# Second attention without mask matmuls, its subtraction on GpSimd, and the last stage's rounding in two parts with 512 columns in PSUM

## The chip, the cores and the metric

The kernel runs on one core of one Trainium2 chip. The metric is the device time of one execution in microseconds (us); lower is better. PE is TensorE, ACT ScalarE, DVE VectorE, POOL GpSimd, SP the engine that issues the DMAs here.

## The reference

Four layers are applied to x (4 x 1024 rows of 256 columns, so 32 tiles of 128 rows), each as x = x + f(layernorm(x)):

```
x = x + attention0(ln(x), ctx, masks)      # 16 heads of 64, 77 keys
x = x + ffn0(ln(x))                        # dense + shared + 6 routed low-rank experts, best 2
x = x + attention1(ln(x), ctx, mask)       # 16 heads of 16, 77 keys
x = x + ffn1(ln(x))

attention1: scores = (q k^T) / 4;  scores = scores + where(mask == 0, -1e9, scores)
            softmax over the 77 keys, times v, times Wo, plus bo
ffn1:       gate, up = Q(x) Q(w_gate)^T, Q(x) Q(w_up)^T     # 256 -> 704 each
            y = Q(silu(gate) * up) Q(w_down)^T              # 704 -> 256
Q(x):       in blocks of 16 columns: scale = max|x| / 6, x / scale rounded to
            {0, .5, 1, 1.5, 2, 3, 4, 6} with its sign, times scale
```

## The kernel before

The whole x stays in SBUF as `X` (32 tiles of 128 rows). Four stages run one after the other, each in a block of its own with one program per engine; inside a stage the tiles are a software pipeline whose order is written out by hand in a function `step` per engine, and engines meet only in semaphores (`wait_ge`, `then_inc`). Matmuls in which precision matters use operands split in a high and a low part: `split_product` (L120 to L122) issues high x high, high x low, low x high.

**Second attention** (`attention_c`, some 480 to 741 us of the profiled execution). In step t PE issues the scores of tile t (four split products over three banks, 462, 462 and 308 columns; after each bank one bf16 matmul, L1456, that adds the mask through an identity), the transposes of tile t+1, those of the output of tile t-2, the transposes of the probabilities of tile t-1 (`probs`), the queries of t+1, the products with the values of t-1 and the output product of t-2. DVE takes the maxima of the scores out of PSUM (L1619, L1622), subtracts them into `c_sc` (L1630), makes the low part of the queries (L1608), and does the rest of the softmax's division, the residual and the statistics for the next layer norm. ACT copies transposes out of PSUM, adds the query bias, and takes the exponential (L1560). POOL adds the output bias (L1412), and before and behind the loop it takes a power for the layer norms (`root`, L189); `shifts` (L1314) on DVE waits for the second of these, and ACT's `layernorm` (L1322) for `shifts`.

**Last stage** (some 741 to 1000 us). In step i one round of Q works on one row block of 960 columns: 704 of the hidden values of tile i-1 and 256 of the normalised input of tile i+4. Q's chain goes over four engines: DVE block maxima (L1332), scale and reciprocals (L1337 to L1341); POOL `divided` (L1348, `q_v`); ACT `enlarged` (L1354, `q_big` = |v| times 2^22); DVE `rounded`, two instructions (L1361, L1366, `q_grid`); POOL `rescaled` (L1376, `q_out`). Beside it PE transposes the quantised rows (L1787, L1806), does gate and up (18 matmuls into `d_ps_g`) and down (18 matmuls of 256 columns into `d_ps_y`, in six chunks of hidden rows of which the last has 64 rows); ACT copies and does silu (L1847); DVE does silu times up (`product`, L1746), the low parts (`low_x` L1724, `low_h` L1732 and L1735) and the residual (L1740). The order of DVE's step i is `rounded(i-2)`, `product(i-1)`, `low_x(i)`, `scales(i)`, `low_h(i-4)`, `residual(i-5)`; POOL's is `rescaled(i-2)`, `divided(i)`. `scales` waits before L1337 for `rescaled(i-2)`, which still reads the scale buffer that L1337 writes:

```
            dve.wait_ge(amax_done, n)
            if has(i - 2):
                dve.wait_ge(q_done, count(i - 2))
            nc.vector.tensor_scalar(s, m, 1.0 / 6.0, 1e-12, ALU.mult, ALU.max).then_inc(scale_done, 1)
```

Of the kernel before, what the change touches and what calls it, by code (L numbers as in the profile page):

```python
# [22 lines left out]
FP32 = mybir.dt.float32  # L23
# [5 lines left out]
ALU = mybir.AluOpType  # L29
# [25 lines left out]
FROWS = [min(P, F - c * P) for c in range(FC)]  # L55
# [23 lines left out]
def chunk_heads(c):  # L79

    return P * c // NK, (P * c + KROWS[c] - 1) // NK

# [46 lines left out]
def build(nc, d, out):  # L129
# [15 lines left out]
    with top:  # L145
# [638 lines left out]
        with ExitStack() as tmp:  # L784
# [48 lines left out]
            moves += [([dn[:, r, c * P:c * P + FROWS[c]] for r in range(DC)], [w[0:FROWS[c], c, :] for w in wd])  # L833
# [28 lines left out]
            with nc.Block() as block:  # L862
                @block.sync
                def _(sp):
# [18 lines left out]
                    sp.wait_ge(ld_vb, 16 * len(places))  # L883
# [257 lines left out]
                def _(dve):  # L1141
# [137 lines left out]
        qin, v, big, qout = (pair("q_" + n, W) for n in ("in", "v", "big", "out"))  # L1279
# [3 lines left out]
        rstd_done = folds["d"][2]  # L1283
        shift_done, xn_ready, xT_done, xT_out, xT_low, gu_done, silu_done, h_done = (
# [40 lines left out]
        def scales(dve, i, u):  # L1325
# [3 lines left out]
            if valid(i + AHEAD):  # L1329
                dve.wait_ge(xn_ready, i + AHEAD + 1)  # L1330
            m, s, r = (span(i, b[:]) for b in (amax, scale[u], inv[u]))
            nc.vector.tensor_reduce(m, blocks(span(i, qin[u][:])), AX.X, ALU.max, apply_absolute_value=True  # L1332
                                    ).then_inc(amax_done, 1)
            dve.wait_ge(amax_done, n)
# [16 lines left out]
        def enlarged(act, i, u):  # L1351
# [4 lines left out]
        def rounded(dve, i, u):  # L1356


            a, b = span(i, v[u][:]), span(i, big[u][:])
            dve.wait_ge(big_done, count(i))  # L1360
            nc.vector.scalar_tensor_tensor(out=a, in0=b, scalar=1.5 * ROUND, in1=a, op0=ALU.max, op1=ALU.add  # L1361
                                           ).then_inc(sum_done, 1)
# [3 lines left out]
            nc.vector.scalar_tensor_tensor(out=span(i, grid[:]), in0=b, scalar=1.5 * ROUND, in1=a, op0=ALU.max,  # L1366
                                           op1=ALU.subtract, reverse1=True).then_inc(grid_done, 1)
# [557 lines left out]
```

## Time and profile before

| | |
|---|---|
| median of 3 runs | 1004.41 us (1000.39 to 1004.53) |
| the profiled execution: own time, span | 1002.45 us, 1000.6 us |
| busy share of the span: PE, DVE, ACT, POOL | 92%, 79%, 54%, 36% |
| weight loads of PE (beside its matmuls) | 84% |
| mean granted TensorE clock | 0.964 of full |

The own time is what the runs are compared by; the span is from the first to the last instruction, and 1.85 us lie around it. The ends of matmuls are modelled, so a PE that is shown as always busy can still wait a little. A DVE instruction is shown starting some 0.08 us before the one ahead of it ends when it does not wait, so spacing is read from start to start.

### The profile page before, as it was taken

Reading aid. Unit: us, or ns where it says so; the run is one execution under the profiler, and the core shown is the slowest. Engines: PE = TensorE matmul, PEld = TensorE weight load, DVE = VectorE, ACT = ScalarE, POOL = GpSimd, SP = SyncE. Lnnn points to the kernel's source line nnn. Section 1 sums busy time; section 2 is a strip of 40 time slices with the busy share of each in tenths; the row PEclk is TensorE's granted clock in tenths of the full one; section 3 lists DMA queues with packets and bytes.
Section 4 is the critical chain, followed back from the end, with each engine's and each line's share of the span. In section 5 each row is a group of like instructions: output and inputs, shape, how many; then the busy total and the mean of one; then the engine's idle time right before and its main releaser. Section 6 shows DMA issues by size and latency. Waiting matters only on the chain. (4 is left out here: it accounts for less than half of the span.)

```text
span 1000.6 us, 19860 instructions
## 1 busy us (share of the span) xinstructions
PE 922.0 (92%) x6150; PEld 836.1 (84%) x6150; DVE 786.5 (79%) x1577; ACT 544.8 (54%) x1861; POOL 361.3 (36%) x307
## 2 busy tenths in 40 slices
PE   7899999999999877768799999999966999999997
PEld 5789999999999866646599999999955888888886
DVE  3787787786777559999677777776778999999985
ACT  3688788887788522233355555555543444444432
POOL 4344343442233337584210001000044445545442
PEclk9999999999999979888799999999979999999999
DMA  9300100100000040001000000000000000000000
GB/s 292 114 2 1 26 2 1 27 1 1 2 1 2 1 160 0 0 2 11 1 0 0 0 0 0 0 0 0 1 1 0 12 21 16 16 21 16 22 17 32
DMA packets 30051, 20.57 MB, mean 21 GB/s; under 512 B 15036, under 2 KB 28716, under 8 KB 29996
## 3 DMA queue, kind: packets, MB, share of 16 engines
q1 hardware_dynamic: 29996, 19.89, 6.7%
q8 instruction: 28, 0.46, 0.2%
q14 instruction: 27, 0.22, 0.1%
HBM read 15.37 MB, written 4.19 MB: 20 GB/s over the span
## 5 line engine op out<-in xcount | busy, mean ns | idle before, releaser
L592 ACT ACTIVATE sx<-sx,mn 128x77 f32<-128x77 f32 x512 | 176.5, 353 | 14.6 <-DVE mn L709 14.6
L403 POOL TENSOR_TENSOR sx<-sx,rs 128x1232 f32<-128x1232 f32 x32 | 72.1, 2253 | 114.7 <-DVE rs L716 114.7
L592 ACT ACTIVATION_READ_ACCUMULATOR sx<-sx,mn 128x1 f32 x512 | 99.4, 194 | 0.0
L1412 POOL TENSOR_TENSOR X<-X,crow 128x256 f32 (+1 forms) x32 | 23.4, 733 | 204.9 <-DVE xn L193 204.9
L1376 POOL TENSOR_TENSOR q_out<-q_grid,q_scale 128x960 f32<-128x960 f32 (+2 forms) x37 | 59.4, 1606 | 82.9 <-DVE q_grid L1366 73.2
L120 PE MATMUL d_ps_g<-wgu_high,xqT_high 128*128 128x512 f32 (+1 forms) x192 | 77.0, 401 | 11.8 <-DVE xqT_low L1724 11.8
L519 PE MATMUL a_ps_y<-VO_high,pT_high 128*128 128x256 f32 x320 | 82.8, 298 | 0.4 <-ACT pT_high L582 0.4
L1348 POOL TENSOR_TENSOR q_v<-q_in,q_inv 128x960 f32<-128x960 f32 (+2 forms) x37 | 61.5, 1663 | 54.4 <-DVE q_inv L1341 54.4
L519 PE MATMUL a_ps_y<-VO_low,pT_high 128*128 128x256 f32 x320 | 78.6, 284 | 0.0
L1483 PE MATMUL c_ps_o<-VB,c_pT 128*128 (+4 forms) x640 | 74.2, 272 | 0.0
L1483 PEld LDWEIGHTS c_ps_o<-VB,c_pT 128*128 128x128 f32 (+1 forms) x640 | 74.0, 192 | 0.0
L121 PE MATMUL d_ps_g<-wgu_low,xqT_high 128*128 128x512 f32 (+1 forms) x192 | 73.5, 383 | 0.0
L122 PE MATMUL d_ps_g<-wgu_high,xqT_low 128*128 128x512 f32 (+1 forms) x192 | 73.5, 383 | 0.0
L1528 ACT ACTIVATE c_xnT<-c_ps_x 128x256 f32<-128x256 f32 x32 | 12.3, 384 | 110.4 <-PE c_ps_x L1431 110.4
L120 PE MATMUL a_ps_s<-M_high,xnT_high 128*128 128x462 f32 (+1 forms) x192 | 70.0, 365 | 1.1 <-DVE VO_low L650 1.1
L1847 ACT ACTIVATE sg<-d_ps_g 128x704 f32<-128x704 f32 x32 | 24.3, 760 | 83.0 <-PE d_ps_g L122 83.0
L122 PE MATMUL a_ps_s<-M_high,xnT_low 128*128 128x462 f32 (+1 forms) x192 | 67.2, 350 | 0.0
L121 PE MATMUL a_ps_s<-M_low,xnT_high 128*128 128x462 f32 (+1 forms) x192 | 67.0, 349 | 0.0
L519 PEld LDWEIGHTS a_ps_y<-VO_high,pT_high 128*128 128x128 f32 x320 | 61.5, 192 | 1.4 <-DVE X L721 0.5
L582 ACT ACTIVATE pT_high<-a_ps_p 128x512 fp32r<-128x512 f32 (+2 forms) x128 | 45.0, 437 | 31.5 <-PE a_ps_p L503 31.0
L519 PEld LDWEIGHTS a_ps_y<-VO_low,pT_high 128*128 128x128 f32 x320 | 61.6, 192 | 0.4
L120 PE MATMUL d_ps_y<-wd_high,hqT_high 128*128 128x256 f32 x192 | 60.4, 314 | 0.6 <-DVE X L1740 0.6
(224 smaller groups left out, 2847.5 us busy)
## 6 DMA issues: line engine op xcount, KB each, us to landing
X<-in_x SPq DMA_DIRECT2D x4, 1024.0 KB, 9.4
out<-X SPq DMA_DIRECT2D x32, 128.0 KB, 1.7
wnat<-in_ffn_gu SPq DMA_DIRECT2D x1, 1408.0 KB, 8.1
mask<-in_mask_a SPq DMA_DIRECT2D x4, 308.0 KB, 6.0
mask<-in_mask_c SPq DMA_DIRECT2D x4, 308.0 KB, 6.6
X<-in_L_WkT SPq DMA_DIRECT2D x2, 512.0 KB, 5.2
X<-in_L_WvT SPq DMA_DIRECT2D x2, 512.0 KB, 9.9
Wq<-in_L_Wq SPq DMA_DIRECT2D x1, 1024.0 KB, 9.0
```

Of the source, the lines that this page charges most:

```text
L120: nc.tensor.matmul(out, lh, rh, start=first, stop=False, **kw)
L121: nc.tensor.matmul(out, lh, rl, start=False, stop=False, **kw)
L122: return nc.tensor.matmul(out, ll, rh, start=False, stop=last, **kw)
L403: nc.gpsimd.tensor_tensor(by_head(sx[:, t % 2, :]), by_head(sx[:, t % 2, :]), rs[:].unsqueeze(2).to_broadcast([P, H, NK]), ALU.mult).then_ ...
L519: mm = nc.tensor.matmul(ps_y[:, 0:D], left[0:KROWS[c], c, :], right[0:KROWS[c], c, slot, :], start=(part == 0 and c == 0 and n == 0), stop ...
L582: op = nc.scalar.activation(high, ps, ACT.Copy)
L592: op = nc.scalar.activation(s, s, ACT.Exp, bias=mn[:, k:k + 1], scale=-1.0, accum_out=sm[:, k:k + 1])
L1348: nc.gpsimd.tensor_tensor(blocks(span(i, v[u][:])), blocks(span(i, qin[u][:])), spread(span(i, inv[u][:])), ALU.mult).then_inc(v_done, 1)
L1376: nc.gpsimd.tensor_tensor(blocks(span(i, qout[u][:])), blocks(span(i, grid[:])), spread(span(i, scale[u][:])), ALU.mult).then_inc(q_done, 1)
L1412: nc.gpsimd.tensor_tensor(X[:, t, :], X[:, t, :], crow[:], ALU.add).then_inc(bias_in, 1)
L1483: mm = nc.tensor.matmul(ps_o[:, h0 * VW:(h1 + 1) * VW], pT[0:KROWS[c], c, :], VB[0:KROWS[c], c, b, 0:(h1 + 1 - h0) * VW], start=(c == 0), ...
L1847: nc.scalar.activation(sg[:], gate, ACT.Silu).then_inc(silu_done, 1)
```

## The change

Second attention: the mask matmuls go; DVE reads the scores with one instruction per bank that negates them and subtracts the mask (`masked_scores`), takes one minimum per head from SBUF (`minima`), and POOL subtracts it (`subtract`, 1232 columns); ACT's exponential then works in place. The query bias is added straight into the high part, the low part is made from PSUM, and the factor 1/4 goes into the weights beforehand. The statistics of the second half of the tiles are taken one step later, and `root` of the last stage stands behind POOL's last `subtract`.

Last stage: of the 960 enlarged values ACT writes the first 512 to a PSUM bank (`ps_b`) and the rest to SBUF, and DVE's two rounding instructions become four. The hidden rows are cut as 64 + 5 x 128, and the chunk of 64 stands twice in the rows that PE transposes (ACT copies it, `repeated`), against a weight chunk that holds the high part in one half and the low part in the other (one more DMA makes it); so down has 17 matmuls, all of 128 rows. DVE's step becomes `rounded(i-2)`, maxima of i, `low_h(i-4)`, reciprocals of i, `product(i)`, `low_x(i+1)`, `residual(i-5)`; PE's down is one step later, behind the transposes.

```diff
-                    sp.wait_ge(ld_vb, 16 * len(places))
+                    sp.wait_ge(low_done, NGU + 1)
+                    sp.dma_start(wd[0][HALF:P, 0, :].bitcast(FP32), wd[1][0:HALF, 0, :].bitcast(FP32)).then_inc(ld_vb, 16)
+                    sp.wait_ge(ld_vb, 16 * (len(places) + 1))
...
-                    nc.vector.tensor_scalar(factor[:], any_c[:], 1.0, None, ALU.add)
+                    nc.vector.tensor_scalar(factor[:], any_c[:], 1.0, -1.0, ALU.add, ALU.mult)
...
+                    nc.vector.tensor_scalar(WT["q"][:], WT["q"][:], DH1 ** -0.5, None, ALU.mult)
...
-            nc.scalar.activation(span(i, big[u][:]), span(i, v[u][:]), ACT.Abs, scale=ROUND).then_inc(big_done, 1)
+            op = nc.scalar.activation(big_far(i, u), far(i, v[u][:]), ACT.Abs, scale=ROUND)
+            if valid(i - 1):
+                if valid(i - 2):
+                    act.wait_ge(near_done, i - 1)
+                op = nc.scalar.activation(ps_b[:], v[u][:, 0:NEAR], ACT.Abs, scale=ROUND)
+            op.then_inc(big_done, 1)
...
+            parts = [(big_far(i, u), far(i, v[u][:]), far(i, grid[:]))]
+            if valid(i - 1):
+                parts.insert(0, (ps_b[:], v[u][:, 0:NEAR], grid[:, 0:NEAR]))
+            for b, a, g in parts:
+                op = nc.vector.scalar_tensor_tensor(out=a, in0=b, scalar=1.5 * ROUND, in1=a, op0=ALU.max, op1=ALU.add)
...
+            for n, (b, a, g) in enumerate(parts):
+                op = nc.vector.scalar_tensor_tensor(out=g, in0=b, scalar=1.5 * ROUND, in1=a, op0=ALU.max,
+                                                    op1=ALU.subtract, reverse1=True)
+                if n + 1 < len(parts):
+                    op.then_inc(near_done, 1)
+            op.then_inc(grid_done, 1)
...
+        def repeated(act, i, u):
+
+            act.wait_ge(q_done, count(i))
+            nc.scalar.activation(qout[u][:, 0:HALF], qout[u][:, HALF:P], ACT.Copy).then_inc(twice_done, 1)
...
-                        for t in range(2):
-                            bias(t)
+                        def subtract(t, u):
+                            pool.wait_ge(min_done, t + 1)
+                            nc.gpsimd.tensor_tensor(by_head(sx[:, u, :]), by_head(sx[:, u, :]),
+                                                    mn[:].unsqueeze(2).to_broadcast([P, H, NK]), ALU.subtract).then_inc(sub_done, 1)
...
+                        for t in range(-2, 2):
+                            step(t, t % 2)
                         root(pool, folds["c"], 1, REST_C)
-                        with pool.Fori(2, T) as t:
-                            bias(t)
+                        with pool.Fori(1, T // 2 - 1) as k:
+                            for u in range(2):
+                                step(2 * k + u, u)
+                        for t in range(T - 2, T):
+                            step(t, t % 2)
                         root(pool, folds["d"], 0, MOST)
...
-                                mm = nc.tensor.matmul(by_head(bank_cols(ps_s, h0, h1)), identb[:],
-                                                      bias_c[:, t, :].unsqueeze(1).to_broadcast([P, h1 - h0, NK]),
-                                                      start=False, stop=True, skip_group_check=True)
...
+                                nc.vector.scalar_tensor_tensor(out=by_head(sx[:, u, h0 * NK:h1 * NK]), in0=by_head(bank_cols(ps_s, h0, h1)),
+                                                               scalar=-1.0, in1=bias_c[:, t, :].unsqueeze(1).to_broadcast([P, h1 - h0, NK]),
+                                                               op0=ALU.mult, op1=ALU.subtract).then_inc(masked, 1)
...
+                            nc.vector.tensor_reduce(mn[:], by_head(sx[:, u, :]), AX.X, ALU.min).then_inc(min_done, 1)
...
                         if has(i - 2):
-                            rounded(dve, i - 2, u)
-                        if valid(i - 1):
-                            product(i - 1, u)
-                        if valid(i):
-                            low_x(i)
+                            rounded(dve, i - 2, u, ps_b)
                         if has(i):
-                            scales(dve, i, u)
+                            block_maxima(dve, i, u)
                         if valid(i - 4):
                             low_h(i - 4, u)
+                        if has(i):
+                            reciprocals(dve, i, u)
+                        if valid(i):
+                            product(i, u)
+                        if valid(i + 1):
+                            low_x(i + 1)
                         if valid(i - 5):
                             residual(i - 5)
...
-                        for c in range(FC):
-                            mm = split_product(nc, ps_y[:, 0:D], [h[0:FROWS[c], c, :] for h in hqT[u]],
-                                               [w[0:FROWS[c], c, :] for w in wd], c == 0, c == FC - 1)
+                        for n, h in enumerate(hqT[u]):
+                            nc.tensor.matmul(ps_y[:, 0:D], h[:, 0, :], wd[0][:, 0, :], start=(n == 0), stop=False)
+                        for c in range(1, FC):
+                            mm = split_product(nc, ps_y[:, 0:D], [h[:, c, :] for h in hqT[u]], [w[:, c, :] for w in wd],
+                                               False, c == FC - 1)
...
+                        if valid(i - 5) and (not ending or i == T):
+                            down(i - 5, 1 - u)
...
+                        if valid(i - 3):
+                            repeated(act, i - 2, u)
```

## Rows read from the trace of the kernel before

**Rows 1.** Windows: us, busy (x instructions) of PE PEld DVE ACT POOL, clock, DMA

```profile
502.00:718.00 216.00, 216.00 (x1759) 203.44 (x1758) 156.48 (x336) 118.86 (x280) 20.52 (x28) 1.00 0.00 0
789.00:955.00 166.00, 166.00 (x989) 143.05 (x989) 161.78 (x251) 73.33 (x134) 83.38 (x46) 1.00 0.05 18
```

**Rows 2.** Timeline, PE, two steps of the second attention: start us, us, instruction

```profile
639.71 0.38 PE L1456 MATMUL c_ps_s<-bias_c,identb 128*128 x1
...
640.00 0.27 PE L121 MATMUL c_ps_s<-KB_low,c_qT_high 128*128 x1
640.11 0.28 PE L122 MATMUL c_ps_s<-KB_high,c_qT_low 128*128 x1
...
641.34 0.31 PE L1456 MATMUL c_ps_s<-bias_c,identb 128*128 x1
641.49 0.38 PE L1431 MATMUL c_ps_x<-ident,xn 128*128 128x128 f32 x2
...
725.04 0.37 PE L1456 MATMUL c_ps_s<-bias_c,identb 128*128 128x462 bf16 x1
```

**Rows 3.** Waits, 789 to 955 us: us in total, times, longest

```profile
PEld d_ps_g L120 <- DVE xqT_low L1724: 2.4, 11, 0.2
```

**Rows 4.** Timeline, DVE, one step of the last stage and the next but one's start

```profile
852.51 1.64 DVE L1361 SCALAR_TENSOR_TENSOR q_v<-q_big,q_v 128x960 f32<-128x960 f32 x1
854.18 1.16 DVE L1366 SCALAR_TENSOR_TENSOR q_grid<-q_big,q_v 128x960 f32<-128x960 f32 x1
855.26 0.88 DVE L1746 TENSOR_TENSOR q_in<-d_ps_g,sg 128x704 f32<-128x704 f32 x1
...
856.39 1.14 DVE L1332 TENSOR_REDUCE q_amax<-q_in 128x60 f32<-128x960 f32 x1
857.57 0.19 DVE L1337 TENSOR_SCALAR q_scale<-q_amax 128x60 f32<-128x60 f32 x1
...
858.55 0.82 DVE L1732 TENSOR_TENSOR hqT_low<-d_ps_h,hqT_high 128x640 fp32r<-128x640 f32 x1
...
867.25 1.64 DVE L1361 SCALAR_TENSOR_TENSOR q_v<-q_big,q_v 128x960 f32<-128x960 f32 x1
```

**Rows 5.** Timeline, POOL, the same step of the last stage

```profile
851.31 1.83 POOL L1348 TENSOR_TENSOR q_v<-q_in,q_inv 128x960 f32<-128x960 f32 x1 [1.22 <-DVE q_inv L1341]
855.58 1.83 POOL L1376 TENSOR_TENSOR q_out<-q_grid,q_scale 128x960 f32<-128x960 f32 x1 [2.44 <-DVE q_grid L1366]
```

**Rows 6.** Groups by shape, whole span: x count, busy us, mean ns, idle before

```profile
L403 POOL TENSOR_TENSOR sx<-sx,rs 128x1232 f32<-128x1232 f32 x32 | 72.1, 2253 | 114.7 <-DVE rs L716 114.7
...
L1560 ACT ACTIVATE c_ex<-c_sc,factor 128x1232 f32<-128x1232 f32 x32 | 42.1, 1315 | 0.5 <-DVE c_sc L1630 0.5
...
L697 DVE SCALAR_TENSOR_TENSOR sx<-a_ps_s,bias_a 128x462 f32<-128x462 f32 x64 | 40.3, 630 | 3.1 <-PE a_ps_s L122 2.9
```

**Rows 7.** Timeline, POOL, DVE and PE, start of the last stage

```profile
742.39 0.62 POOL L1376 TENSOR_TENSOR q_out<-q_grid,q_scale 128x256 f32<-128x256 f32 x1 [1.63 <-DVE q_grid L1366]
743.12 0.17 DVE L1337 TENSOR_SCALAR q_scale<-q_amax 128x16 f32<-128x16 f32 x1 [0.48 <-POOL q_out L1376]
...
746.19 0.79 PE L120 MATMUL d_ps_g<-wgu_high,xqT_high 128*128 128x512 f32 x1 [4.10 <-DVE xqT_low L1724]
```

**Rows 8.** Timeline, POOL and ACT, end of the second attention

```profile
726.67 4.18 POOL L189 TENSOR_TENSOR rstd<-var,power 128x24 f32<-128x24 f32 x1 [8.70 <-DVE var L183]
...
732.58 0.59 ACT L1322 ACTIVATE q_in<-X,shift,rstd 128x256 f32<-128x256 f32 x1
```

**Rows 9.** Timeline, POOL, start of the second attention

```profile
493.78 2.92 POOL L189 TENSOR_TENSOR rstd<-var,power 128x16 f32<-128x16 f32 x1 [10.19 <-DVE var L183]
```

**Rows 10.** Timeline, PE, end of one down product of the last stage

```profile
965.23 0.28 PE L122 MATMUL d_ps_y<-wd_high,hqT_low 128*128 128x256 f32 x1
...
965.99 0.88 PE L1806 MATMUL d_ps_h<-ident,q_out 128*128 128x128 f32 x6
```

**Rows 11.** DMA issues of the page: KB each, median us from issue to landing

```profile
out<-X SPq DMA_DIRECT2D x32, 128.0 KB, 1.7
```

More of the change, by code:

```diff
@@ L54 @@
 FC = -(-F // P)
-FROWS = [min(P, F - c * P) for c in range(FC)]
+HALF = F - (FC - 1) * P
+assert 2 * HALF == P
 GU = 2 * F // P
@@ L81, in chunk_heads, with hidden_rows @@
     return P * c // NK, (P * c + KROWS[c] - 1) // NK
+def hidden_rows(c):
+    return slice(0, HALF) if c == 0 else slice(HALF + (c - 1) * P, HALF + c * P)
 def bank_cols(ps, h0, h1):
@@ L832, in build @@
             NGU = len(moves)
-            moves += [([dn[:, r, c * P:c * P + FROWS[c]] for r in range(DC)], [w[0:FROWS[c], c, :] for w in wd])
+            moves += [([dn[:, r, hidden_rows(c)] for r in range(DC)], [w[0:HALF if c == 0 else P, c, :] for w in wd])
                       for c in range(FC)]
@@ L1278, in build @@
         pair = lambda name, n: [place(held_c, f"{name}{u}", [P, n]) for u in range(2)]
-        qin, v, big, qout = (pair("q_" + n, W) for n in ("in", "v", "big", "out"))
+        NEAR = BANK
+        qin, v = (pair("q_" + n, W) for n in ("in", "v"))
+        rest = pair("q_big", W - NEAR)
+        qout = pair("q_out", HALF + W)
         scale, inv = (pair("q_" + n, W // BLK) for n in ("scale", "inv"))
@@ L1330, in scales, with reciprocals @@
                 dve.wait_ge(xn_ready, i + AHEAD + 1)
-            m, s, r = (span(i, b[:]) for b in (amax, scale[u], inv[u]))
+            m = span(i, amax[:])
             nc.vector.tensor_reduce(m, blocks(span(i, qin[u][:])), AX.X, ALU.max, apply_absolute_value=True
                                     ).then_inc(amax_done, 1)
+        def reciprocals(dve, i, u):
+            n = count(i)
+            m, s, r = (span(i, b[:]) for b in (amax, scale[u], inv[u]))
             dve.wait_ge(amax_done, n)
@@ L1405, in attention_c, with steps @@
                 PG = [(0, 4), (4, 8), (8, KC)]
+                def steps(eng, step):
+                    for t in range(-1, 2):
+                        step(t, t % 2)
+                    with eng.Fori(1, T // 2 - 1) as k:
+                        for u in range(2):
+                            step(2 * k + u, u)
+                    for t in range(T - 2, T + 2):
+                        step(t, t % 2)
                 with nc.Block() as block:
@@ L1501, in out_product, with step @@
                             mm.then_inc(y_done, 1)
-                        def step(t):
+                        def step(t, u):
                             if valid(t):
@@ L1518, in step @@
                                 out_product(t - 2)
-                        pipeline(pe, step, -1, 2, T - 2, T + 2)
+                        steps(pe, step)
                     @block.scalar
@@ L1591, in step @@
                                 layernorm(act, 3, 1)
-                        pipeline(act, step, -1, 2, T - 2, T + 2)
+                        steps(act, step)
                     @block.vector
@@ L1686, in _ @@
                         dve.wait_ge(rstd_done, 1)
-                        pipeline(dve, step, -2, EARLY - 1, T - 2, T + 2)
+                        for t in range(-2, EARLY):
+                            step(t, t % 2)
+                        with dve.Fori(EARLY // 2, T // 2 - 1) as k:
+                            for u in range(2):
+                                step(2 * k + u, u)
+                        for t in range(T - 2, T + 2):
+                            step(t, t % 2)
         attention_c()
@@ L1699, in build @@
             ps_y = bank(tmp, "d_ps_y")
+            ps_b = bank(tmp, "d_ps_b")
             gate, upper = ps_g[:, 0:F], ps_g[:, F:2 * F]
-            FULL = sum(r == P for r in FROWS)
             FIRST, LO, HI, LAST = -1, BEHIND + 1, T - BEHIND - 1, T + BEHIND
```

161 lines of the change are left out of this document (79 added, 82 removed).

## The prediction

> **What bounds the kernel now.** I read the busy windows first, to see which engine fills each stage the change touches. In the second attention PE is busy in all 216 us of its steady part and DVE in 156; in the last stage PE is busy throughout and DVE in 161.8 of 166; the clock is 1.00, its upper level of 2.4 GHz, in both [rows 1]. So the attention is bound by PE alone, and a matmul that goes there is worth its length; in the last stage two engines are full and both must shrink. The timeline of PE gives the attention's step: the same mask matmul stands at 639.71 and, 11 tiles later, at 725.04, so a step is 85.33 / 11 = 7.76 us [rows 2]. For the last stage I asked the waits who follows whom: PE waits for DVE's `low_x`, 2.4 us in 11 of some 22 steps, about 0.1 a step [rows 3]. The timeline of DVE shows why: two steps are 867.25 - 852.51 = 14.74, so 7.37 a step, and one instruction follows the other without a gap [rows 4]. DVE bounds this stage and PE is 0.1 behind, at 7.26. The reader should also see the first rounding instruction: 1.64 us where the second, of the same size, takes 1.16 [rows 4]. POOL's `divided` runs from 851.31 to 853.14, and the instruction ends 1.01 after that [rows 5]: it stood until POOL was done. Both read two operands from SBUF; the instructions with one operand in PSUM show no such stretch.
>
> **Second attention, what goes.** Three mask matmuls a tile. The first: from 639.71 to the next but one's start at 640.00 are 0.29, of which the 154-column matmul between has 0.11 (640.00 to 640.11), so 0.18; the second has the same 462 columns, 0.18 again; the last, before the transposes, 641.49 - 641.34 = 0.15 [rows 2]. That is 0.51 a tile, and 31 steps x 0.51 = 15.8 us. Below, nothing is on PE's way if another chain takes over; above, the cold steps at the start give a little more.
>
> **What could take over.** The softmax chain is longer now, since POOL enters it. From the end of the first three matmuls (639.71) the scores end 1.78 later, 1.27 without the masks [rows 2]. Then, with rows for the same shapes: the last masked bank at most 0.63; two instructions of 256 columns before the minima, 0.3 each (one of 704 and one of 256 columns take 856.39 - 855.26 = 1.13 together [rows 4]); minima of 1232 columns, 1.43 (1.14 for 960 [rows 4], 272 more at 1.07 ns); POOL's subtraction 2.25, the same tile size as its multiplication in the first attention; the exponential 1.32 [rows 6]. With five signals of 0.11 (742.39 + 0.62 to 743.12 [rows 7]) that is 8.05. PE asks for the result in the next step, four transposes of some 0.11 behind the scores: 1.27 + 0.44 + 7.25 = 8.96. About 0.9 is left, less what DVE waits for ACT ahead of the minima, some 0.3. So I take the full 0.51. DVE's own sum stays near 5.8 of 7.25 and ACT loses an instruction; both are covered by PE.
>
> **What is added at its ends.** `root` for the last stage now stands behind POOL's last subtraction, and DVE's `shifts` waits for it; behind `shifts` on DVE stand a residual and `low_out`, for which PE's output product waits, and behind `layernorm` on ACT stand the copies of the last probabilities. Before, `root` began at 726.67, when its input was ready, and `layernorm` ran at 732.58 [rows 8]. After: from 726.67 three masked banks (1.6), `low_out` (0.3), minima (1.43), subtraction (2.25), then `root` (4.18) and three signals (0.3): 736.7, so 4.2 late, and the rest of the stage with it. At the start the statistics of the second half come one step later, so DVE's fifth normalisation waits for a `root` of 2.92 [rows 9]; between 0 and 2.9 lost, I take 2, since the step before it is short by the gain. Sum of the attention: -15.8 + 4.2 + 2.0 = -9.6.
>
> **Last stage, start.** `low_x(0)` moves from step 0 to step -1, ahead of the fold of statistics. The reciprocals of step -1 begin at 743.12; with 0.66 for them and 0.4 for `low_x`, gate and up start near 744.3 where they started at 746.19 [rows 7]: -1.9.
>
> **Last stage, DVE's step.** The maxima now follow the rounding directly, and the reciprocals must wait for POOL's `rescaled` of the same step; before, `product` and `low_x` lay between and hid it. From the row at 855.26, the first start behind the rounding: POOL starts at 855.58 and ends at 857.41, 2.15 later [rows 4, 5]; with a signal, reciprocals at 2.26. Maxima (1.06) and the merged `low_h` (0.87) lie under that. Then reciprocals 857.57 to 858.55, 0.98; `product` and `low_x` 1.13; residual 0.33; rounding: 960 columns take 1.08 as one instruction (854.18 to 855.26) and 1.13 as two, so twice 1.13 and a signal, 2.36 [rows 4]. Sum 7.06 against 7.37: -0.31 a step, in 22 steps -6.8. The stall behind POOL is gone in this sum: `divided` starts at about 3.3 and ends at 5.2; the part with both operands in SBUF starts after 2.26 + 0.98 + 1.13 + 0.33 + 0.6 = 5.3.
>
> The trace does not show rounding from PSUM. The nearest rows are `product`, 704 columns from PSUM in 0.88, and the first attention's 462 columns from PSUM in 0.63 [rows 4, 6]: 1.03 ns a column, so 1.14 at 960, where SBUF alone took 1.16. Bounds: no more than SBUF, or 0.63 / 462 per column, 0.70 for 512 instead of 0.61, twice, 0.18 a step. I take no more, since the line through both rows is the nearer.
>
> The Trainium skill (VectorE: DVE Perf Modes, The TRN2 errata) charges a Vector instruction 120 cycles from PSUM against 58 from SBUF. By the rows the sum stays at 7.06; by the page, estimated, two instructions cost 0.065 more each, the step is 7.19, and the whole 2.9 us later.
>
> **Other engines there.** PE loses one matmul and the change to 64 rows: from 965.23 to the next transposes at 965.99 one full and three narrow matmuls take 0.76 [rows 10]; two full ones at 0.19 or less replace them, at least 0.38 less, so 6.88 at most. That is the floor of the step: at most -0.49, 10.8 us. In the last four tiles, where DVE has 704 columns only, PE bounds and gains 4 x 0.38 = 1.5. ACT gets one more write, one copy and less in `hidden`; it is busy 73 of 166 [rows 1]. Its write to the single PSUM bank waits for DVE's third rounding instruction; behind it stand silu and the copies, which are wanted over 1.5 later. The copy `repeated` waits for POOL's end at 2.15 and is wanted by PE near 3.6. Costed at nothing, covered by that; without cover 0.3 a step. The added DMA of 64 KB follows the others well before the block ends, under DVE's adds; uncovered it costs a landing, 1.7 [rows 11]. The extra scaling of weights lies in a DVE wait, else 0.6 once. The last chain to the end I take as even, within 1.
>
> **Sum.** -9.6 - 1.9 - 6.8 - 1.5 = -19.8. From the profiled execution's own 1002.45 this gives 982.65, so 983; that execution lies 2 under the median of the runs.
>
> **The rivals.** (1) The last stage's step stays at 7.37, the wait for `rescaled` eating what the stall gives back. For: the chain rounding, POOL, reciprocals is now a loop, and 0.3 more in it is enough. Against: its parts are all rows. 982.65 + 6.8 = 989.5. (2) The loop is shorter than I add it up and PE's floor holds, and the start costs nothing: -4.0 - 2.0, 976.7. For: part of the gain at POOL is signals. Against: the wait for the buffer scale is certain. (3) Operands from PSUM cost more, the 0.13 to 0.18 a step of the bounds: 985.5 to 986.6; speaking for it is only the steeper reading of one row. (4) Other side: POOL's subtraction bounds the attention. Each microsecond beyond the 0.6 to 0.9 of slack is paid in 31 steps; 19.8 / 31 = 0.64, so from 2.25 + 0.75 + 0.64 = 3.64 us on the change loses. At 4.0, 994 + 19 = 1013. For: POOL's reads can be held up by DVE as DVE's were by POOL. Against: in that stretch DVE's instructions have one operand in PSUM. (5) A smaller form of that, 3.4 to 3.6, leaves the time as it was, about 1000.
>
> **How the numbers follow.** Forecast 0.42 (979 to 987); rivals (1) 0.17, (2) 0.18, (3) 0.10, (4) 0.07, (5) 0.06. The likeliest is 983. The range reaches to (1) and (2) with 4 us each, the start's and the middle matmul's uncertainty: 973 to 993; outside are (4), (5) and tails of 0.03 to 0.04 each side. A change of 0.5%, 5 us, is what a measurement here can tell. Faster, under 997.4, hold the forecast and (1) to (3): 0.87; same 0.06; slower 0.07.
>
> **What would show it.** Right: attention steps of 7.25 without mask matmuls, PE never waiting for the exponential; POOL's `root` some 6 later in the last attention step and DVE idle before `shift`; in the last stage DVE waiting some 0.3 for `q_out` before L1337's successor, no rounding part over 0.7, steps near 7.06. Wrong: waits of PE on the exponential, subtractions over 3 us, or rounding parts that still end with POOL.

## The result and the profile after

The changed kernel takes 979.69 us (median of 4 runs, 977.98 to 980.69), the one before 1003.29 in the same comparison; the ratio is 0.977, 95% interval 0.975 to 0.979. The forecast was 983, range 973 to 993. The profiled executions took 980.60 and 1002.45: -21.85, where the forecast's terms sum to -19.8. The total is near; the terms are not all so: misses of opposite sign cancelled, which was luck.

Start marks on PE cut both executions into the same stretches: the first score matmul of tiles 0, 5 and 31 of the second attention, and the first gate and up matmul of tiles 0, 6, 26 and 31 of the last stage. Each number is a difference of two starts in PE's timeline (the last to the end of the span).

| stretch, us | before | after | difference |
|---|---|---|---|
| up to the scores of tile 0 | 482.51 | 483.58 | +1.07 |
| attention, scores 0 to 5 | 40.24 | 38.03 | -2.21 |
| attention, scores 5 to 31 (26 steps) | 201.64 (7.755 a step) | 186.76 (7.183) | -14.88 |
| its end, scores 31 to gate and up 0 | 21.80 | 26.63 | **+4.83** |
| last stage, gate and up 0 to 6 | 43.95 | 41.49 | -2.46 |
| last stage, 6 to 26 (20 steps) | 147.40 (7.370) | 141.53 (7.076) | -5.87 |
| last stage, 26 to 31 | 36.28 | 33.91 | -2.37 |
| from there to the end | 26.77 | 26.95 | +0.18 |

The first line is stages that the change does not run in: in the profiles of the kernels below this mark lay between 480.1 and 488.0, so nothing is made of it. The steady lines, the end of the attention and the last five steps repeat from profile to profile within 0.1 wherever the code in them is the same (the end with the unread matmuls of experiment 2 is the exception); they are the measure in what follows. The two stretches in which the clock changes level (scores 0 to 5, gate and up 0 to 6) repeat less well: scores 0 to 5 take 38.0 in most profiles of kernels with the change's code there, at a granted clock of 0.93, but 40.2 and 40.4 in two (experiments 10 and 12), at 0.85. So the -2.21 of the table, read at 0.89 before and 0.93 after, is not the change alone.

Windows of the changed kernel over four stretches, the end of the attention in two parts (columns as in [rows 1]):

```profile
521.61:708.37 186.76, 186.76 (x1562) 184.96 (x1561) 146.18 (x312) 103.47 (x235) 77.03 (x52) 1.00 0.00 0
708.37:714.56 6.19, 5.61 (x45) 5.07 (x44) 5.07 (x15) 3.10 (x6) 0.76 (x1) 1.00 0.00 0
714.56:735.00 20.44, 13.19 (x57) 11.35 (x56) 10.54 (x35) 7.38 (x16) 9.02 (x8) 0.50 0.00 0
776.49:918.02 141.53, 139.99 (x863) 124.06 (x861) 133.69 (x241) 71.14 (x140) 72.83 (x41) 1.00 0.06 19
```

The attention is still PE's alone (186.76 of 186.76). In the last stage PE now has gaps (139.99 of 141.53) and DVE sets the step. The two lines between are the surprise: from 714.56 on the granted clock is 0.50, its lower level of 1.2 GHz, and over the whole 26.63 us between the stages it is 0.62. The kernel before keeps the upper level to 740.40, behind its attention:

```profile
724.39:740.40 16.01, 13.04 (x101) 11.35 (x99) 12.79 (x42) 7.97 (x18) 6.30 (x5) 1.00 0.01 2
```

**Attention.** PE's timeline of the changed kernel, one step; the mask matmuls of [rows 2] are gone, and the same mark comes 7.18 later:

```profile
643.75 0.37 PE L126 MATMUL c_ps_s<-KB_high,c_qT_high 128*128 x1
...
644.37 0.24 PE L126 MATMUL c_ps_s<-KB_high,c_qT_high 128*128 x1
644.45 0.27 PE L127 MATMUL c_ps_s<-KB_low,c_qT_high 128*128 x1
...
650.93 0.37 PE L126 MATMUL c_ps_s<-KB_high,c_qT_high 128*128 x1
```

The new softmax, by groups of shape (count | busy us, mean ns | idle before), costs what the forecast took for it from rows of the same or near shapes [rows 4, 6]:

```profile
L1464 POOL TENSOR_TENSOR c_sx<-c_sx,c_mn 128x1232 f32<-128x1232 f32 x32 | 72.0, 2250 | 25.4 <-DVE c_mn L1689 25.4
L1689 DVE TENSOR_REDUCE c_mn<-c_sx 128x16 f32<-128x1232 f32 x32 | 45.7, 1428 | 0.0
L1680 DVE SCALAR_TENSOR_TENSOR c_sx<-c_ps_s,bias_c 128x462 f32<-128x462 f32 x64 | 37.8, 630 | 7.5 <-PE c_ps_s L128 7.5
```

**Last stage.** One step of DVE, against [rows 4], and POOL in it, against [rows 5]:

```profile
863.99 1.15 DVE L1345 TENSOR_REDUCE q_amax<-q_in 128x60 f32<-128x960 f32 x1
865.05 0.95 DVE L1798 TENSOR_TENSOR hqT_low<-d_ps_h,hqT_high 128x768 fp32r<-128x768 f32 x1
866.24 0.19 DVE L1354 TENSOR_SCALAR q_scale<-q_amax 128x60 f32<-128x60 f32 x1 [0.24 <-POOL q_out L1412]
...
867.22 0.89 DVE L1809 TENSOR_TENSOR q_in<-d_ps_g,sg 128x704 f32<-128x704 f32 x1
...
868.69 0.68 DVE L1393 SCALAR_TENSOR_TENSOR q_v<-d_ps_b,q_v 128x512 f32<-128x512 f32 x1
869.29 0.61 DVE L1393 SCALAR_TENSOR_TENSOR q_v<-q_big,q_v 128x448 f32<-128x448 f32 x1
869.93 0.69 DVE L1399 SCALAR_TENSOR_TENSOR q_grid<-d_ps_b,q_v 128x512 f32<-128x512 f32 x1
870.54 0.61 DVE L1399 SCALAR_TENSOR_TENSOR q_grid<-q_big,q_v 128x448 f32<-128x448 f32 x1
871.07 1.15 DVE L1345 TENSOR_REDUCE q_amax<-q_in 128x60 f32<-128x960 f32 x1
```

```profile
864.31 1.83 POOL L1412 TENSOR_TENSOR q_out<-q_grid,q_scale 128x960 f32<-128x960 f32 x1 [2.26 <-DVE q_grid L1399]
867.30 1.83 POOL L1365 TENSOR_TENSOR q_v<-q_in,q_inv 128x960 f32<-128x960 f32 x1 [1.17 <-DVE q_inv L1358]
```

The forecast's order of events is all here: reciprocals wait 0.24 for `q_out`; `divided` ends at 869.13, 5.14 after the maxima began; the part with both operands in SBUF begins at 5.30, the part beside `divided` has its operand in PSUM and takes 0.68.

**The end of the attention.** One wait of PE, then POOL, DVE, ACT and PE of the changed kernel, against [rows 8] and [rows 7], and then three instructions of the kernel before that those rows do not show:

```profile
711.84 0.41 PE L1529 MATMUL c_ps_p<-ident,c_sx 128*128 128x128 f32 x2 [0.40 <-ACT c_pT L1604]
713.80 2.25 POOL L1464 TENSOR_TENSOR c_sx<-c_sx,c_mn 128x1232 f32<-128x1232 f32 x1 [5.59 <-DVE c_mn L1689]
716.00 4.17 POOL L195 TENSOR_TENSOR rstd<-var,power 128x24 f32<-128x24 f32 x1
716.08 1.32 ACT L1613 ACTIVATE c_sx<-c_sx,factor 128x1232 f32<-128x1232 f32 x1 [3.30 <-POOL c_sx L1464]
720.21 0.18 DVE L1327 SCALAR_TENSOR_TENSOR shift<-mean,rstd 128x24 f32<-128x24 f32 x1 [4.46 <-POOL rstd L195]
720.43 0.60 ACT L1335 ACTIVATE q_in<-X,shift,rstd 128x256 f32<-128x256 f32 x1 [2.76 <-DVE shift L1327]
722.11 4.32 PE L1542 MATMUL c_ps_o<-VB,c_pT 128*128 128x34 f32 x20
732.26 0.66 PE L1852 MATMUL d_ps_x<-ident,q_out 128*128 128x128 f32 x2 [1.32 <-PEq L1456]
735.00 0.79 PE L126 MATMUL d_ps_g<-wgu_high,xqT_high 128*128 128x512 f32 x1 [2.08 <-DVE xqT_low L1790]
```

```profile
729.84 1.32 ACT L1560 ACTIVATE c_ex<-c_sc,factor 128x1232 f32<-128x1232 f32 x1 [0.45 <-DVE c_sc L1630]
734.04 2.32 PE L1483 MATMUL c_ps_o<-VB,c_pT 128*128 128x34 f32 x20
741.43 0.66 PE L1787 MATMUL d_ps_x<-ident,q_out 128*128 128x128 f32 x2 [1.32 <-PEq L1407]
```

Counted from the start of the scores of tile 31 (724.39 before, 708.37 after), `root` begins at 7.63 instead of 2.28, `layernorm` at 12.06 instead of 8.19, the exponential at 7.71 instead of 5.45, the products with the values at 13.74 instead of 9.65, and these take 4.32 instead of 2.32: the half clock can be read off that one row. The last stage's first transposes come at 23.89 instead of 17.04. The clock fell at 714.56, behind waits of PE of 0.40 and 0.18 and ahead of the longer ones (0.59 and 2.23 for the softmax, then 1.03 to 2.08). The kernel before has the wait of 0.40 at the same place and one of 0.67 behind it, and keeps the upper level until 740.40, so the trace alone does not say why the one falls there and the other does not.

### The profile page after: what moved, and what is told of

The parts are those of the page before. It is cut to its first block and busy times, and to the rows that moved or that the text cites. A ratio compares the mean times of both kernels' runs of the same rounds, so it can differ in the third digit from the quotient of the medians.

```text
span 978.9 us, 19448 instructions
## 1 busy us (share of the span) xinstructions
PE 893.6 (91%) x6022; PEld 825.6 (84%) x6022; DVE 770.8 (79%) x1610; ACT 544.7 (56%) x1861; POOL 430.3 (44%) x339
## 5 line engine op out<-in xcount | busy, mean ns | idle before, releaser
L1613 ACT ACTIVATE c_sx<-c_sx,factor 128x1232 f32<-128x1232 f32 x32 | 42.4, 1326 | 76.2 <-POOL c_sx L1464 76.2
L1464 POOL TENSOR_TENSOR c_sx<-c_sx,c_mn 128x1232 f32<-128x1232 f32 x32 | 72.0, 2250 | 25.4 <-DVE c_mn L1689 25.4
L1365 POOL TENSOR_TENSOR q_v<-q_in,q_inv 128x960 f32<-128x960 f32 (+2 forms) x37 | 59.4, 1606 | 43.8 <-DVE q_inv L1358 43.8
L1542 PEld LDWEIGHTS c_ps_o<-VB,c_pT 128*128 128x128 f32 (+1 forms) x640 | 76.2, 196 | 1.6 <-issue 1.1
L1542 PE MATMUL c_ps_o<-VB,c_pT 128*128 (+4 forms) x640 | 76.5, 277 | 1.0 <-DVE c_onT_low L1671 1.0
L692 DVE TENSOR_TENSOR pT_low<-a_ps_p,pT_high 128x512 fp32r<-128x512 f32 (+2 forms) x128 | 56.1, 481 | 5.4 <-ACT pT_high L588 4.5
```

The lines of the kernel that those rows point to most:

```text
L692: op = nc.vector.tensor_tensor(low, ps, high, ALU.subtract)
L1365: nc.gpsimd.tensor_tensor(blocks(span(i, v[u][:])), blocks(span(i, qin[u][:])), spread(span(i, inv[u][:])), ALU.mult).then_inc(v_done, 1)
L1464: nc.gpsimd.tensor_tensor(by_head(sx[:, u, :]), by_head(sx[:, u, :]), mn[:].unsqueeze(2).to_broadcast([P, H, NK]), ALU.subtract).then_inc( ...
L1542: mm = nc.tensor.matmul(ps_o[:, h0 * VW:(h1 + 1) * VW], pT[0:KROWS[c], c, :], VB[0:KROWS[c], c, b, 0:(h1 + 1 - h0) * VW], start=(c == 0), ...
```

## The experiments

Twelve kernels ran, all but the last three with one edit to the changed kernel. Times are medians; "stretch" is a line of the table above.

**1. `root` ahead of the last subtraction.**

```diff
-                        for t in range(T - 2, T):
-                            step(t, t % 2)
-                        root(pool, folds["d"], 0, MOST)
+                        step(T - 2, 0)
+                        root(pool, folds["d"], 0, MOST)
+                        step(T - 1, 1)
```

> The changed kernel with one line moved: POOL takes root for the last stage ahead of its last subtraction, not behind it. Theory (the order on POOL costs the attention its end): root starts near 710.6 instead of 716.0, shift follows near 714.9 instead of 720.2, the last subtraction starts 1.0 later; the distance from the scores of tile 31 to the gate and up product of tile 0, 26.6 us, falls by 3.5 to 4.5, and the time from 979.7 to about 975.7. Rival (the last tile's softmax at the lower clock sets the end, and root is hidden by it): the distance stays or grows by up to 1.0, time 979.7 to 980.7.

979.33 us: no change. `root` did start at 2.28 again, and `layernorm` at 10.20, but the end fell only from 26.63 to 25.38, and gate and up 0 to 6 rose from 41.49 to 42.20; 0.5 in all. Its rows, POOL, DVE and ACT (708.53 is 2.28 behind its scores of tile 31):

```profile
708.53 4.17 POOL L195 TENSOR_TENSOR rstd<-var,power 128x24 f32<-128x24 f32 x1 [2.44 <-DVE var L189]
712.68 2.25 POOL L1464 TENSOR_TENSOR c_sx<-c_sx,c_mn 128x1232 f32<-128x1232 f32 x1
713.69 1.27 DVE L1327 SCALAR_TENSOR_TENSOR shift<-mean,rstd 128x24 f32<-128x24 f32 x1
716.45 0.59 ACT L1335 ACTIVATE q_in<-X,shift,rstd 128x256 f32<-128x256 f32 x1
```

The theory falls: with `root` 5.35 earlier the products with the values come only 1.25 earlier (12.49), and they still run at half clock.

**2. Unread matmuls where PE waits.**

```diff
+                        def extra(n):
+                            for _ in range(n):
+                                nc.tensor.matmul(ps_x[:], Wo[0][:, 0, 0:P], wgu[0][:, 0, 0:BANK], start=True, stop=True,
+                                                 skip_group_check=True)
...
+                                if is_tile(t, T):
+                                    extra(8)
                                 probs(t - 1, 1 - u, 0, 2)
```

(`extra(3)` and `extra(10)` before the last third of the transposes in steps 31 and 32, `extra(5)` before the last output product, eight such matmuls into `ps_y` before gate and up of tile 0.)

> The changed kernel with matmuls of 512 columns whose result nobody reads, put into PE's program where it waits at the end of the attention and before the first gate and up product (3, 8, 10, 5 and 8 of them). They remove no wait and no instruction. Theory (the waits of the longer last softmax let the granted clock fall to its lower level for 23.9 us, and the work behind them runs at half speed: the last product with the values 4.32 instead of 2.15, output products 1.4 to 1.6 instead of 0.8, the first gate and up product at 0.43 a matmul instead of 0.23): the clock stays 1.00 there, the distance from the scores of tile 31 to the first gate and up product falls from 26.6 to 23 to 24, time 976 to 977. Rival (the clock costs nothing, the softmax chain over DVE, POOL and ACT sets the end): distance 26 or more, time 979.5 or more.

974.58 us, 5.1 less. The end takes 24.39 and gate and up 0 to 6 39.92, 3.8 less together, though no wait was removed. The window over the end, and from PE's timeline the products with the values and the first transposes of the last stage:

```profile
705.48:729.87 24.39, 22.02 (x135) 18.68 (x133) 15.55 (x50) 10.46 (x22) 9.80 (x8) 0.93 0.00 1
```

```profile
719.02 2.32 PE L1542 MATMUL c_ps_o<-VB,c_pT 128*128 128x34 f32 x20
727.12 0.41 PE L1865 MATMUL d_ps_x<-ident,q_out 128*128 128x128 f32 x2 [1.31 <-PEq L1456]
```

The clock is 0.93 instead of 0.62, the products take 2.32 again, and the transposes lie 21.64 behind the scores of tile 31, against 23.89. So the clock has at least 2.25 of the 6.85 by which they came later. In experiment 12, with the same code in this stretch, the clock stays at 1.00: the end takes 23.68, the transposes lie at 20.94, and the clock's part is 2.95. Up to 1.6 more lies in the next stretch: of the four kernels with these matmuls two take 39.92 there and two 41.43 and 41.44, as one or two short spells at the lower level fall into it. The first three of the unread matmuls fill the wait of 0.40 ahead of the place where the clock fell.

**3. The statistics of the second half back in their old steps.**

```diff
-                            if is_tile(t, 0) or is_tile(t, 1):
-                                for k in range(REST.start + t * G, REST.start + (t + 1) * G):
+                            if is_tile(t, -1) or is_tile(t, 0):
+                                for k in range(REST.start + (t + 1) * G, REST.start + (t + 2) * G):
...
-                            if is_tile(t, 1):
+                            if is_tile(t, 0):
                                 dve.wait_ge(stats_b, T // G)
...
-                        for t in range(-2, 2):
+                        for t in range(-2, 1):
                             step(t, t % 2)
                         root(pool, folds["c"], 1, REST_C)
+                        step(1, 1)
```

> The changed kernel with the statistics of the second half of the tiles, their fold and POOL's root back one step earlier. Theory (DVE waits 1.23 for that root ahead of the fifth normalisation, and steps 2 and 3 of the attention, 8.95 and 8.01, pay for it): these two come near 7.6, the first two steps longer by 0.5 to 1.4, net 0.5 to 1.5 less, time 978.2 to 979.2. Rival (the statistics only move the work, 1.4 us of DVE a step, in front of another chain): no change, 979.7.

979.01 us (977.21 to 980.55) against 979.69: the medians do not tell theory and rival apart. In the profiles scores 0 to 5 take 37.85 instead of 38.03, and the steps seem to change places (8.03, 8.20, 7.25, 7.18, 7.19 for 7.62, 6.27, 8.95, 8.01, 7.18). But the clock over them is 0.84 here and 0.93 in the changed kernel. The profile of experiment 12, whose code in these steps is the change's, has nearly the same clock; the two windows, this experiment first:

```profile
480.35:518.20 37.85, 36.02 (x255) 34.73 (x256) 28.55 (x65) 16.62 (x38) 17.41 (x11) 0.84 0.01 1
480.13:520.52 40.39, 36.77 (x255) 34.81 (x256) 28.39 (x65) 16.52 (x38) 17.48 (x11) 0.85 0.00 1
```

Its steps are 8.04, 8.19, 8.95, 8.03 and 7.18. At a like clock the first two steps are therefore no longer with the statistics in them, and the two behind them, in which DVE waited 1.23 for `root`, are 2.54 shorter. That is the theory, and more than it asked for, in one pair of profiles; the medians show only 0.7 of it.

**4. One more POOL instruction in the softmax chain.**

```diff
                             pool.wait_ge(min_done, t + 1)
+                            nc.gpsimd.tensor_tensor(idle[:], crow[:], crow[:], ALU.add)
```

> The changed kernel with one more POOL instruction of 128 x 256 (0.73 us) into a scratch buffer ahead of each subtraction of the second attention. It measures how far the softmax chain is from bounding the stage. By the forecast's slack of 0.6 to 0.9 the step stays at 7.18 or grows to 7.31: time 979.7 to 984. Rival (the trace after the change shows the exponential ending only 0.3 to 0.6 before the transposes that wait for it, less a signal of 0.1): slack 0.2 to 0.5, step 7.41 to 7.7, time 986 to 995.

985.11 us. Steps are now 7.18 and 7.55 in turn, 7.366 on the mean, and PE waits for the exponential in every second one. The added instruction took 0.61, not 0.73:

```profile
640.03 0.61 POOL L1464 TENSOR_TENSOR c_idle<-crow 128x256 f32<-128x256 f32 x1 [0.50 <-DVE c_mn L1690]
PEld c_ps_p L1530 <- ACT c_sx L1614: 4.8, 12, 0.7
```

The subtraction behind it starts at 640.60, so the dose is 0.57 a step. Of this 0.18 shows and 0.39 is hidden on the mean: one step hides 0.20, the next all of it. The step lies between the two expectations, and the hidden part in the rival's 0.2 to 0.5. The rival that POOL's subtraction bounds the attention was some 0.4 us a step away.

**5. and 6. All enlarged values in SBUF: as one instruction, and cut at 512 as in the change.**

```diff
-            parts = [(big_far(i, u), far(i, v[u][:]), far(i, grid[:]))]
-            if valid(i - 1):
-                parts.insert(0, (ps_b[:], v[u][:, 0:NEAR], grid[:, 0:NEAR]))
+            parts = [(span(i, rest[u][:]), span(i, v[u][:]), span(i, grid[:]))]
```

```diff
+            parts = [(far(i, rest[u][:]), far(i, v[u][:]), far(i, grid[:]))]
+            if valid(i - 1):
+                parts.insert(0, (rest[u][:, 0:NEAR], v[u][:, 0:NEAR], grid[:, 0:NEAR]))
```

(In both, `rest` has 960 columns and ACT fills it with one instruction.)

> The changed kernel with all 960 enlarged values in SBUF and two rounding instructions, as before the change, in the new order of DVE. Theory (an instruction with two operands in SBUF stands until POOL's instruction ends): divided ends 0.44 after the rounding begins, so the first instruction takes about 1.45 where 1.16 is clean; against the 2.48 of the four parts the pair takes 1.48 + 1.08 = 2.56, the step grows from 7.09 to 7.17 and the time by 1.8 to 981.5. Rival (the hold belonged to the old order, splitting only costs): pair 1.17 + 1.08 = 2.25, step 6.86, time 974.7.

> The changed kernel with the same cut at 512 columns and four rounding instructions, but all enlarged values in SBUF, written by ACT in one instruction. It tells the place of the operand from the cut. Theory (hold): the first part, which begins while POOL is in divided, takes about 0.98 instead of 0.68, the other three 0.6 or less; step 7.09 + 0.1 to 0.16, time 981.9 to 983.2. Rival (no hold, PSUM is only the dearer operand): the two near parts 0.06 shorter each, step 6.97, time 977.

987.17 and 990.29 us; the steady steps are 7.314 and 7.452 against 7.076. DVE, first the whole, then the cut version with POOL's `divided` of the same step:

```profile
870.57 1.46 DVE L1386 SCALAR_TENSOR_TENSOR q_v<-q_big,q_v 128x960 f32<-128x960 f32 x1
872.06 1.16 DVE L1392 SCALAR_TENSOR_TENSOR q_grid<-q_big,q_v 128x960 f32<-128x960 f32 x1
```

```profile
872.41 1.83 POOL L1365 TENSOR_TENSOR q_v<-q_in,q_inv 128x960 f32<-128x960 f32 x1 [1.17 <-DVE q_inv L1358]
873.79 1.53 DVE L1388 SCALAR_TENSOR_TENSOR q_v<-q_big,q_v 128x512 f32<-128x512 f32 x2
875.36 1.23 DVE L1394 SCALAR_TENSOR_TENSOR q_grid<-q_big,q_v 128x512 f32<-128x512 f32 x2
876.50 1.15 DVE L1345 TENSOR_REDUCE q_amax<-q_in 128x60 f32<-128x960 f32 x1
```

The hold (a DVE instruction with both operands in SBUF does not end until POOL's instruction beside it has ended) is there in both. In the cut version POOL ends at 874.24 and DVE's first two parts at 875.32, 1.08 later: from 873.79 to 875.36 they need 1.57 where the change needs 1.24 (868.69 to 869.93). The second two need 1.14 (875.36 to 876.50), as the change's do with PSUM (869.93 to 871.07): an operand from PSUM is neither dearer nor cheaper. So the cut alone costs 0.14 a step (7.452 - 7.314) and the PSUM bank gives back 0.38 (7.452 - 7.076). The expected growth was smaller (0.08 and 0.1 to 0.16) because I had set the longer of the change's two steps against the shorter one of these kernels; both alternate.

**7. Reciprocals behind `product` and `low_x`, where they were.**

```diff
-                        if has(i):
-                            reciprocals(dve, i, u)
                         if valid(i):
                             product(i, u)
                         if valid(i + 1):
                             low_x(i + 1)
+                        if has(i):
+                            reciprocals(dve, i, u)
```

> The changed kernel with reciprocals behind product and low_x, where they stood before the change. The wait for rescaled (0.24 a step) is then covered, but POOL's divided starts some 0.9 later and reaches into the rounding. Theory (a part with two operands in SBUF stands until POOL ends, the part with one in PSUM does not): the second rounding part, 0.61, ends about 0.5 behind divided and takes near 1.2, so 0.6 - 0.24 more a step, step 7.4, time 979.7 + 24 x 0.3 = 987. Rival (only the wait mattered): step 6.90 as with a buffer of its own for the scale, time 975.5.

994.99 us, step 7.635, where 7.4 was expected. POOL and DVE in one step:

```profile
863.16 1.83 POOL L1365 TENSOR_TENSOR q_v<-q_in,q_inv 128x960 f32<-128x960 f32 x1 [1.96 <-DVE q_inv L1358]
863.43 0.68 DVE L1393 SCALAR_TENSOR_TENSOR q_v<-d_ps_b,q_v 128x512 f32<-128x512 f32 x1
864.03 1.44 DVE L1393 SCALAR_TENSOR_TENSOR q_v<-q_big,q_v 128x448 f32<-128x448 f32 x1
```

This is the cleanest view of the hold. Both parts run beside the same POOL instruction: the one with an operand in PSUM takes its 0.68, the one with both in SBUF takes 1.44 instead of 0.61 and ends at 865.47, 0.48 after POOL (864.99). The hold costs 0.83 here, where 0.6 was expected, and that is the missing 0.2 of the step. The new order of DVE and the bank belong together; with either undone most of the last stage's gain is lost.

**8. A buffer of its own for the new scale.**

```diff
-            m, s, r = (span(i, b[:]) for b in (amax, scale[u], inv[u]))
+            moved = has(i) and valid(i - 3)
+            m, s, r = (span(i, b[:]) for b in (amax, fresh if moved else scale[u], inv[u]))
...
+        def keep_scale(act, i, u):
+            act.wait_ge(scale_done, count(i))
+            nc.scalar.activation(span(i, scale[u][:]), span(i, fresh[:]), ACT.Copy).then_inc(kept_done, 1)
```

> The changed kernel with a buffer of its own for the new scale in the last stage's steady part: reciprocals write it without waiting for rescaled, and ACT copies it to the old place behind rescaled. It takes away what makes DVE wait for q_out (0.24 a step, 5.1 us in 20 of 23 steps). Theory (DVE bounds the stage through this wait, PE's floor is 6.75): step 7.09 to 6.85, 22 to 24 steps, time 979.7 - 5.5 = 974.2. Rival (PE, or the chain rounding, POOL, ACT, bounds the step as well): the wait turns up elsewhere, step 7.0 or more, time 977.5 or more.

975.49 us, 4.2 less; step 6.889, 0.19 less. Windows of its steady stretch:

```profile
775.40:913.18 137.78, 137.78 (x863) 124.12 (x861) 134.80 (x241) 73.73 (x160) 72.58 (x41) 1.00 0.06 19
```

(ACT makes the copy in every steady step, and POOL's `rescaled` waits for it.) The wait for `q_out` was worth most of its 0.24; PE has no gap left, so the rest would have to come from PE.

**9. 18 matmuls in down.**

```diff
-                        for n, h in enumerate(hqT[u]):
-                            nc.tensor.matmul(ps_y[:, 0:D], h[:, 0, :], wd[0][:, 0, :], start=(n == 0), stop=False)
+                        split_product(nc, ps_y[:, 0:D], [h[0:HALF, 0, :] for h in hqT[u]], [w[0:HALF, 0, :] for w in wd],
+                                      True, False)
```

> The changed kernel with the old product of the chunk of 64 rows: three matmuls over 64 rows in place of two over 128, so 18 in down. Theory (PE is close behind DVE, and its 0.4 to 0.5 a step had to go as well): PE's step 6.75 + 0.45 = 7.2 passes DVE's 7.09, so 0.1 to 0.15 in each of the 20 steady steps and 0.45 in each of the last five, time 979.7 + 4.5 = 984. Rival (DVE hides it but for the last five steps): 979.7 + 2 = 982.

986.46 us, 6.8 more. Every step is 7.24, also the last five, and PE is full:

```profile
775.57:920.37 144.80, 144.80 (x884) 127.63 (x882) 135.53 (x241) 70.85 (x140) 72.85 (x40) 1.00 0.05 18
```

Against 6.73 to 6.76 in the last three steps of the change, the three narrow matmuls cost 0.5. Without this part the last stage would have kept under half of its step's gain (7.37 to 7.24 instead of 7.08).

**10. to 12. Together.** First 1 and 2; then 1, 2 and 8; then 2 and 8.

> The changed kernel with root ahead of POOL's last subtraction and with the unread matmuls at the attention's end together. Alone they took 0.4 and 5.1 off. Theory (root's late start and the fallen clock are separate costs of the same end, and the first was hidden by the second): with the clock held root's 1.25 at the product with the values comes through, 979.7 - 5.1 - 1.2 = 973.4. Rival (the last softmax sets the end at either clock, root is no part of it): 974.2 to 974.6.

> The candidate that should beat both kernels: root ahead of the last subtraction, the unread matmuls, and the buffer of its own for the new scale. The gains lie in different stretches and should add: 979.7 - 5.1 - 0.4 to 1.2 - 4.2 = 969.2 to 970.0. Rival (they overlap, as PE with its step of 6.9 near its floor of 6.75 leaves nothing): 971 to 974.

> The changed kernel with the unread matmuls and the buffer of its own for the scale, root left behind the subtraction. Together with root the three gave 971.5, where the sums of the single gains are 970.4 without root's and 970.0 with it. If root's place is worth nothing at the held clock, as the 975.5 of the pair with it against 974.6 without says, this gives 970.4 to 971.5; if moving it costs there, 970.4 or less; if it was worth its 1.2 after all, 972 to 972.7.

975.51, 971.51 (ratio to before 0.970, interval 0.967 to 0.973) and 971.62 us (0.967 to 0.973). The first came out above both of its expectations; in the second the gains overlap a little, as its rival had it. The gains of 2 and 8 nearly add (9.3 alone, 8.1 together). `root`'s place shows nothing in either pair, but the pair does not settle what it is worth at full clock: with it the copies of the probabilities begin at 10.84 instead of 12.58 behind the scores of tile 31, yet the products with the values begin at 13.57 against 13.54, since PE is in the unread matmuls when the copies come. A shorter row of them was not tried. The best version is 8 us under the change.

## Why the prediction was right or wrong

- **The mask matmuls** were worth 0.572 a step, not 0.51. The forecast took 0.11 for the first matmul of 154 columns, as for those behind it; without a mask matmul ahead it takes 0.08 (644.37 to 644.45). So a mask matmul of 462 columns cost 0.21, twice, and 0.15 for the last: 0.57. The term mis-sized, -15.8, measures -17.7 in 31 steps.
- **The softmax chain** had the durations forecast (0.63, 1.43, 2.25, 1.33), and did not take over. Its slack was put at 0.6 to 0.9; experiment 4 shows 0.39 hidden on the mean, so the margin against the rival was thinner than forecast.
- **The start** was forecast at +2.0 for DVE's wait on `root`. The first five steps gained 2.21 of 5 x 0.572 = 2.86, which would leave a cost of 0.65; but the clock over them was 0.89 before and 0.93 after. At a like clock the wait costs 2.54 (experiment 3 against 12). So the term stood, as far as one pair of profiles can show, and what the sum gained here came at least in part from the clock's level in these executions.
- **The end** was the large miss. The forecast said that `shifts` comes 4.2 late "and the rest of the stage with it". `layernorm` came 3.9 late, as forecast; the first transposes of the last stage came 6.85 late. The failed step is the price of that lateness, and `root`'s place is borne out as its cause only in part: with `root` moved 1.25 of the 6.85 went away (and 0.7 of that came back behind it), with the clock held 2.25 to 2.95. What the sum lacked is that at this end the granted clock goes to its lower level, 1.2 GHz, and the work behind takes nearly twice as long (4.32 for 2.32). Matmuls in PE's waits keep it up; which wait lets it fall, the runs do not show. At a clock of 1.00 the delay is 3.9 (20.94 for 17.04), that of `layernorm` and near the 4.2 of the forecast; how much of it is the exponential, 2.26 later, and how much `root`, stays open.
- **The start of the last stage** was -1.9; from its first transposes to gate and up it is 2.74 for 4.76 [rows 7], -2.0. Right.
- **DVE's step** was forecast at 7.06 and is 7.076, by the parts that were forecast: `q_out` 0.24 (0.3), the four rounding parts 2.38 to 2.48 (2.36), no hold, SBUF and PSUM at one price. The first rival, that the wait for `rescaled` eats what the hold gives back, falls: the wait is worth 0.19 a step (experiment 8), the bank 0.38 (experiment 6). The Trainium skill (VectorE: DVE Perf Modes, The TRN2 errata) has 120 cycles for an operand from PSUM against 58; experiment 6 measures 1.14 both ways, and the measurement decides.
- **The hold** was read from [rows 4, 5] alone; experiments 5 to 7 show it. The Trainium skill (SBUF — State Buffer, Who interferes with whom) states it: a Vector instruction with two SBUF inputs contends with a GpSimd instruction that reads SBUF, and the one that starts first blocks the other. The trace agrees: beside `divided` the part with two takes 1.44 where it takes 0.61 alone, and the part with one takes its 0.68.
- **PE's floor** was 6.88 at most and is 6.73 to 6.76, so narrow matmuls cost 0.5, not 0.38; the last stage from gate and up 0 to the end gave -10.5 where the sum had -8.3.

Against the forecast's terms the end lost 2.5 more (+4.83 for +4.2 - 1.9), and the stages ahead of the attention 1.1; the mask matmuls gave 1.9 more, the start 1.35 (in part the clock's level), the last stage 2.2. These cancel to 1.9, and so the total came out near.

## What to carry to other kernels

Where a bound engine's chain is made longer but stays hidden in the steady part, price its two ends by themselves: there nothing hides it, PE waits, and a lower clock can stretch the work behind (here 4.32 for 2.32). Before two short stretches are compared, compare the clock over them: here a saving of 2.5 was hidden by it. A matmul that nobody reads, put where PE waits anyway, was worth more here than reordering what it waited for. And where DVE and POOL share the work, one operand in PSUM, or an order in which the two-operand instruction starts after POOL has ended, takes the stall away; cutting the instruction without that only adds its fixed price.

## What the runs showed of the hardware beyond the forecast

The hold reaches small instructions too: in experiment 1 `shift`, 24 columns from two SBUF operands, took 1.27 instead of 0.18, from 713.69 until the subtraction's end at 714.93. What is held seems not to advance meanwhile: 512 and 448 columns ended 1.08 after POOL, 448 alone 0.48, about their whole length undisturbed. And the end of a stage costs more than its waits: in the changed kernel the values of tile 31 ran at half clock (4.32), in the kernel before at full clock (2.32), though the waits of PE ahead of the fall, 0.40 and 0.18, are no longer than those of the kernel before.
